# Skewed position scores with the heads innermost and 128 columns, and zero fills ahead of the gathers

### Which function is being tuned?

```python
# t = 1024, h = 4 heads, hd = 16, MAX_REL = 30
final_mat = jnp.clip(rng[None, :] - rng[:, None], -MAX_REL, MAX_REL) + MAX_REL
rel = enc[final_mat]                       # (t, t, d), 61 different rows
...
pos = (rel @ Wpos.T + bpos).reshape(t, t, h, hd)
qk_score = jnp.einsum('bhtd,bhsd->bhts', q + u_bias, k)
pos_score = jnp.einsum('bhtd,tshd->bhts', q + v_bias, pos)
scores = (qk_score + pos_score) / math.sqrt(hd)
attn = jax.nn.softmax(scores, axis=-1)
ctx = jnp.einsum('bhts,bhsd->bhtd', attn, v)
```

### What was edited?

The position scores are written straight into `bias`, with the head as the innermost index, and not into `pad`; `bias` holds 192 columns of four heads for each block, of which the first 128 serve as the padded row (33 columns of padding ahead of the 61 scores, 34 behind). The store takes 128 columns x 4 heads for each position, and the read comes back in four groups of 32 partitions, each 96 columns wide. The corners are now six regions a unit, filled from `pend` (the end values in a tensor of their own) after the store has landed. Every later reader of `bias` takes a head's columns with a step of four elements. On GpSimd the fills of `vt`, `mx`, `wTb` and `lnT` stand ahead of the gathers; the fill of `kst` is done by VectorE early in the kernel. Since `pad` no longer lies under `prob`, waits that protected it go.

```diff
@@ -14,6 +14,7 @@
...
+ONES = 0x3F803F80
 P = 128
@@ -37,17 +38,19 @@
...
 NR = 2 * REL + 1
-HALF = 64
-LPAD = HALF + 1
-PW = 192
 WIN = 192
 EDGE = 32
+LPAD = EDGE + 1
+PW = 128
+SPAN = 3 * EDGE
 NP6 = 96
...
 LAG = 3
+CORNERS = ((32, 64, 0, 32, 0), (64, 128, 0, 64, 0), (96, 128, 64, 96, 0), (0, 64, 128, 192, 1), (64, 96, 160, 192, 1),
+           (0, 32, 96, 128, 1))
 QKG = ((0, 0), (0, 1), (1, 0), (0, 2), (2, 0), (1, 1))
@@ -226,7 +229,7 @@
...
         cdiag = sb("cdiag", [P, KC // 2, E])
-        posb = sb("posb", [P, NH, NR])
+        posb = sb("posb", [P, NR, NH])
         prod = sb("prod", [P, TC, NW, E])
@@ -267,8 +270,7 @@
...
-        pad = probf.rearrange("p (c n h w) -> p c n h w", c=NC, n=TC, h=NH)
-        bias = sb("bias", [P, B, NT, NH, WIN])
+        bias = sb("bias", [P, B, NT, WIN, NH])
         pend = sb("pend", [P, B, NT, NH, 2])
@@ -289,12 +291,12 @@
...
-        ff = [bias[:, b, 0:TC].rearrange("p n h w -> p (n h w)")[:, k * CT:(k + 1) * CT] for b in range(B)
+        ff = [bias[:, b, 0:TC].rearrange("p n w h -> p (n w h)")[:, k * CT:(k + 1) * CT] for b in range(B)
               for k in range(TC * NH * WIN // CT)]
...
         wbc = ((ff[4], ff[5], ff[10], ff[11]), [sb(f"wbc1_{p}", [P, CT])[:] for p in range(NPAIR)])
-        spare = bias[:, 1].rearrange("p n h w -> p (n h w)").bitcast(I32)
+        spare = bias[:, 1].rearrange("p n w h -> p (n w h)").bitcast(I32)
         xrep, xsh = spare[0:V + NW, 0:B * T], spare[0:V + NW, B * T:2 * B * T]
@@ -314,10 +316,16 @@
...
-        def padding(c, at, to, of):
-
-            rows_ = pad[:, c].rearrange("p n h w -> p (n h) w")
-            return rows_[:, :, at:to], rows_[:, :, of:of + 1].to_broadcast([P, TC * NH, to - at])
+        def padding(b, c, at, to, of):
+
+            pad = bias[:, b, c * TC:(c + 1) * TC]
+            return pad[:, :, at:to, :], pad[:, :, of:of + 1, :].to_broadcast([P, TC, to - at, NH])
+
+        def corner(b, c, r, at, to, side):
+
+            ns = slice(c * TC, (c + 1) * TC)
+            far = pend[r, b, ns, :, side].rearrange("p n (o h) -> p n o h", o=1)
+            return bias[r, b, ns, at:to, :], far.to_broadcast([r.stop - r.start, TC, to - at, NH])
@@ -369,15 +377,15 @@
...
                     sp.wait_ge(sem("padmid"), TC * (i + 1))
-                    sp.dma_start(skew[b, ns].rearrange("n h p c -> p (n h) c"),
-                                 pad[:, c].rearrange("p n h c -> p (n h) c")).then_inc(sem(f"skew_out{c}"), 16)
+                    sp.dma_start(skew[b, c], bias[:, b, ns, 0:PW, :].rearrange("p n w h -> p n (w h)")
+                                 ).then_inc(sem(f"skew_out{c}"), 16)
                     if c == 0:
...
                     sp.wait_ge(sem(f"skew_out{c}"), 16 * (b + 1))
-                    for g in range(2):
-                        half = bias[HALF * g:HALF * g + HALF, b, ns].rearrange("p n h w -> p (n h) w")
-                        sp.dma_start(half[:, :, HALF * g:HALF * g + 2 * HALF], skewed(skew, b, ns, g)
-                                     ).then_inc(sem(f"biased{i}"), 16)
+                    for g in range(P // EDGE):
+                        r = slice(EDGE * g, EDGE * g + EDGE)
+                        sp.dma_start(bias[r, b, ns, EDGE * g:EDGE * g + SPAN, :].rearrange("p n w h -> p n (w h)"),
+                                     skewed(skew, b, c, g)).then_inc(sem(f"biased{i}"), 16)
@@ -401,29 +409,26 @@
...
             after(nc.gpsimd.memset(carry[:, 0:1], 0.0), "pool_set", 3)
+            after(nc.gpsimd.memset(vt[:, :, :, :, HD:32], 0.0), "vt_zero", 1)
+            after(nc.gpsimd.memset(vt[:, :, :, :, HD:HD + 1], 1.0), "st_set", 1)
+            after(nc.gpsimd.memset(mx[:], -3.0e38), "st_set", 2)
+            after(nc.gpsimd.memset(wTb[:], 0.0), "wTb_zero", 1)
+            after(nc.gpsimd.memset(lnT[E:P, :], 0.0), "lnT_zero", 1)
             pool.wait_ge(sem("idx"), 1)
...
                                             ).then_inc(sem(f"gathered{n // TC}"), 16)
-            after(nc.gpsimd.memset(lnT[E:P, :], 0.0), "lnT_zero", 1)
-            after(nc.gpsimd.memset(kst[NP6:P, :, :, :], 1.0), "st_set", 1)
-            after(nc.gpsimd.memset(vt[:, :, :, :, HD:32], 0.0), "vt_zero", 1)
-            after(nc.gpsimd.memset(vt[:, :, :, :, HD:HD + 1], 1.0), "st_set", 2)
-            after(nc.gpsimd.memset(mx[:], -3.0e38), "st_set", 3)
-            after(nc.gpsimd.memset(wTb[:], 0.0), "wTb_zero", 1)
             n_corners = 0
...
-                    pool.wait_ge(sem("padmid"), b * NT + (c + 1) * TC)
-                    for g, at, of in ((0, 2 * HALF, LPAD + NR - 1), (1, 0, LPAD)):
-                        r = slice(HALF * g, HALF * g + HALF)
-                        corner = bias[r, b, c * TC:(c + 1) * TC].rearrange("p n h w -> p (n h) w")[:, :, at:at + HALF]
-                        score = pad[r, c].rearrange("p n h w -> p (n h) w")[:, :, of:of + 1]
+                    pool.wait_ge(sem(f"skew_out{c}"), 16 * (b + 1))
+                    pool.wait_ge(sem("far"), b + 1)
+                    for p0, p1, at, to, side in CORNERS:
                         n_corners += 1
-                        after(nc.gpsimd.tensor_copy(corner, score.to_broadcast([HALF, TC * NH, HALF])), "corners", n_corners)
+                        after(nc.gpsimd.tensor_copy(*corner(b, c, slice(p0, p1), at, to, side)), "corners", n_corners)
@@ -514,23 +519,18 @@
...
                     c = k - 5
-                    if b:
-                        act.wait_ge(sem(f"skew_out{c}"), 16 * b)
-                        act.wait_ge(sem("corners"), 2 * (c + 1))
                     for n in range(c * TC, (c + 1) * TC):
                         act.wait_ge(sem("pe_pos"), b * NT + n + 1)
-                        af(pad[:, c, n % TC, :, LPAD:LPAD + NR],
-                           bank[tower_bank(b) + n % 2][:, 0:NH * NR].rearrange("p (h r) -> p h r", h=NH), ACT.Copy, "padmid")
+                        af(bias[:, b, n, LPAD:LPAD + NR, :].rearrange("p r h -> p (r h)"),
+                           bank[tower_bank(b) + n % 2][:, 0:NH * NR], ACT.Copy, "padmid")
                     act.wait_ge(sem("padmid"), b * NT + (c + 1) * TC)
-                    af(*padding(c, 0, LPAD, LPAD), ACT.Copy, "padded")
-                    af(*padding(c, LPAD + NR, PW, LPAD + NR - 1), ACT.Copy, "padded")
+                    af(*padding(b, c, 0, LPAD, LPAD), ACT.Copy, "padded")
+                    af(*padding(b, c, LPAD + NR, PW, LPAD + NR - 1), ACT.Copy, "padded")
...
                 if u == 0 and j == 0:
-                    act.wait_ge(sem("corners"), 2 * UNITS)
-                    for c in range(NC):
-                        act.wait_ge(sem(f"skew_out{c}"), 16 * B)
+                    act.wait_ge(sem("h0"), UNITS)
                 for e in (2 * (STEPS * u + j), 2 * (STEPS * u + j) + 1):
@@ -646,6 +646,7 @@
...
             dve.wait_ge(sem("ld_oh"), 32)
+            link(v.memset(kst[NP6:P, :, :, :].rearrange("p b h t -> p (b h t)").bitcast(U32), ONES))
             v.tensor_scalar(onehot[0:V, :], xrep[0:V, :], iota[0:V, :], None, ALU.is_equal).then_inc(sem("onehot"), 1)
@@ -661,7 +662,7 @@
...
             for h in range(NH):
-                v.tensor_scalar(posb[0:E, h, :], bank[2][0:E, 256:256 + NR], col("bpos", 0, E),
+                v.tensor_scalar(posb[0:E, :, h], bank[2][0:E, 256:256 + NR], col("bpos", 0, E),
                                 c64("heads")[:, h:h + 1], ALU.add, ALU.mult).then_inc(sem("tab"), 1)
@@ -868,7 +869,7 @@
...
                 v.tensor_tensor_reduce(out=junk[:, i % 2, 0:hi - lo], in0=s1024[:, lo:hi],
-                                       in1=bias[:, b, n, h, o:o + hi - lo], scale=1.0, scalar=-3.0e38,
+                                       in1=bias[:, b, n, o:o + hi - lo, h], scale=1.0, scalar=-3.0e38,
                                        op0=ALU.add, op1=ALU.max, accum_out=mx[:, b, n, h, 1:2]).then_inc(sem("mx"), 1)
@@ -1123,13 +1124,13 @@
...
                             last = mm(bank[tower_bank(b) + 3][:, n * 2 * NH:(n + 1) * 2 * NH], qv[:, n * P:(n + 1) * P],
-                                      posb[:, :, 0::NR - 1], start=True, stop=True)
+                                      posb[:, 0::NR - 1, :].rearrange("e f h -> e h f"), start=True, stop=True)
                         last.then_inc(sem("pe_far"), 1)
...
                         mm(bank[tower_bank(b) + n % 2][:, 0:NH * NR], qv[:, n * P:(n + 1) * P],
-                           posb[:].rearrange("e h r -> e (h r)"), start=True, stop=True).then_inc(sem("pe_pos"), 1)
+                           posb[:].rearrange("e r h -> e (r h)"), start=True, stop=True).then_inc(sem("pe_pos"), 1)
@@ -1172,7 +1173,7 @@
...
                 def position(j0, j1, n, at, q0=0, q1=P):
-                    return mm(o[at:at + j1 - j0, n * P + q0 - t0:n * P + q1 - t0], bias[:, b, n, h, j0:j1],
+                    return mm(o[at:at + j1 - j0, n * P + q0 - t0:n * P + q1 - t0], bias[:, b, n, j0:j1, h],
                               ident[:, q0:q1], start=False, stop=True)
```

(25 more changed lines are left out.)

### What did one profiled run look like?

How to read it: one execution, slowest core, us unless ns; L and a number is a source line. 1 busy time by engine, 2 the same in 40 slices (tenths; PEclk the granted TensorE clock), 3 DMA queues, 4 the chain that set the end, 5 groups by cost and what they waited for, 6 DMA issues and landing times.

```text
span 443.2 us, 5282 instructions
## 1 busy us (share of the span) xinstructions
PE 330.1 (74%) x1909; PEld 179.1 (40%) x1909; DVE 238.4 (54%) x677; ACT 179.9 (41%) x292; POOL 85.2 (19%) x88
## 2 busy tenths in 40 slices
PE   3150836752858937667259999999989999999996
PEld 3030313511236822245024544543545355455664
DVE  1565044899448763868544676586675111424411
ACT  0001423032533342236044457557647855636522
POOL 2877777793000110003000000000000000000000
PEclk9999996565887566769655999999999999998969
DMA  5311111100000799507993000000000000000000
GB/s 146 107 26 27 27 27 28 24 15 0 0 3 0 147 234 212 95 0 161 256 223 59 2 1 0 2 1 1 1 1 1 1 1 0 1 13 1 13 13 12
DMA packets 25378, 20.90 MB, mean 47 GB/s; under 512 B 4816, under 2 KB 21540, under 8 KB 25284
## 3 DMA queue, kind: packets, MB, share of 16 engines
q1 hardware_dynamic: 23304, 18.46, 19.0%
q0 software_dynamic: 2048, 2.10, 2.6%
HBM read 12.16 MB, written 8.39 MB: 46 GB/s over the span
## 4 chain that ended last, share of the span: by engine, by line
PE 53%; DVE 18%; DMA 9%; POOL 7%; issue 6%; ACT 5%; SPq 0%; DVEq 0%; ACTq 0%; POOLq 0%
PE ps L1171 10%; POOL prob L407 7%; PE ps L1204 6%; PE ps L1149 6%; PE ps L1175 5%; DMA bias<-skewed 4%; PE ps L1303 4%; DMA skewed<-prob 4%; PE ps L1312 3%; PE ps L1287 3%; PE ps L1087 3%; PE ps L982 2%; DVE rs L628 2%; ACT prob L435 2%; PE ps L1302 1%
## 5 line engine op out<-in xcount | busy, mean ns | idle before, releaser
L435 ACT ACTIVATE prob<-ps 128x512 f32<-128x512 f32 (+1 forms) x144 | 78.4, 571 | 69.1 <-PE ps L1175 45.8
L407 POOL DMA_INDIRECT prob<-in_table,idx x64 | 63.3, 989 | 26.6 <-issue 19.2
L1171 PE MATMUL ps<-qst,kst 99*32 99x32 bf16 (+4 forms) x336 | 63.5, 266 | 3.4 <-ACT prob L435 2.0
L864 DVE TENSOR_REDUCE mx<-ps 128x1 f32<-128x96 f32 (+6 forms) x56 | 36.7, 656 | 40.5 <-PE ps L1149 40.4
L1149 PE MATMUL ps<-kst,qst 96*128 96x512 bf16 x128 | 43.8, 432 | 16.9 <-DMA qst<-query_key_parts 8.9
L1175 PE MATMUL ps<-ident,bias 128*32 128x32 f32 (+1 forms) x352 | 46.6, 242 | 0.0
L866 DVE TENSOR_REDUCE mx<-ps 128x1 f32<-128x864 f32 (+6 forms) x56 | 36.3, 649 | 17.2 <-DMA bias<-skewed 17.0
L1171 PEld LDWEIGHTS ps<-qst,kst 99*32 99x32 bf16 (+3 forms) x336 | 25.7, 99 | 43.9 <-ACT prob L435 14.5
L1204 PE MATMUL ps<-prob,vt 128*32 128x512 f32 x256 | 35.3, 616 | 0.0
L1175 PEld LDWEIGHTS ps<-ident,bias 128*32 128x32 f32 (+1 forms) x352 | 32.5, 146 | 2.8 <-issue 0.7
L1149 PEld LDWEIGHTS ps<-kst,qst 96*128 96x128 bf16 x128 | 10.2, 105 | 42.4 <-DVE mx L870 20.5
(11 more groups left out here) (207 smaller groups left out, 471.1 us busy)
## 6 DMA issues: line engine op xcount, KB each, us to landing
skewed<-prob SPq DMA_DIRECT2D x4, 1536.0 KB, 10.4
bias<-skewed SPq DMA_DIRECT2D x8, 512.0 KB, 7.4
query_key_parts<-part SPq DMA_DIRECT2D x6, 256.0 KB, 2.0
qst<-query_key_parts SPq DMA_DIRECT2D x12, 128.0 KB, 5.4
kst<-query_key_parts SPq DMA_DIRECT2D x12, 128.0 KB, 5.9
prob<-in_table,idx POOLq DMA_INDIRECT x64, 2.5
w<-in_w SPq DMA_DIRECT2D x1, 576.0 KB, 11.0
bias<-in_x SPq DMA_DIRECT2D x1, 544.0 KB
```

What stands on the lines that cost most here:

```text
L407: pool.indirect_dma_start(emb[:, n, k, :], None, a["table"], bass.IndirectOffsetOnAxis(ap=idx[:, k, n:n + 1].bitcast(U32), axis=0)).then_i ...
L435: nc.scalar.activation(out, in_, func, **kw).then_inc(sem(done), 1)
L864: v.tensor_reduce(mx[:, b, n, h, 0:1], s1024[:, 0:lo], AX.X, ALU.max)
L1171: return mm(o[at:at + s1 - s0, q0 - t0:q1 - t0], kst[0:rows_, b, h, s0:s1], qst[0:rows_, b, h, q0:q1], start=True, stop=stop)
```

### What were the times without the change?

| what | before |
|---|---|
| time, median of 3 runs | 448.19 us (444.17 to 455.51) |
| the profiled execution, its span | 443.2 us, mean granted TensorE clock 0.853 |
| busy: PE, DVE, ACT, POOL | 330.1, 238.4, 179.9, 85.2 us |
| chain that ended last, by engine | PE 53%, DVE 18%, DMA 9%, POOL 7%, ACT 5%, issue 6% |
| store of the skewed scores (`skewed<-prob`) | 4 issues of 1,536 KB, median 10.4 us to landing |
| read back (`bias<-skewed`) | 8 issues of 512 KB, median 7.4 us to landing |

### What was predicted before the run?

It took one chain of dependences, not an engine's throughput, to set the time where the change acts: 8.4 + 11 + 1 - 2 - 2 = 16 us off 448.2, so 432, put at 430 for a higher TensorE clock; range 417 to 441.

### What happened to the run time?

The kernel now needs 2.9% more time.

The changed kernel takes 457.54 us, median of 4 runs (455.01 to 458.73), against a median of 449.49 for the kernel before beside it. The ratio is 1.0293, 95% interval 1.0218 to 1.0369: it became slower by 2.9%. Some executions here are slower, most of them at a lower granted clock; ratios with an interval compare the fast ones alone, medians take all runs, so the two can differ by a per cent or so. The kernel before spreads from 441.3 to 458.8 us over all its runs, so differences of a few us are read from the traces.

What follows compares the result with a forecast made beforehand.

Steps and rivals of the forecast that it cites:

- the zero fills: Ahead of the attention: moving GpSimd's constant fills shortens two stretched VectorE operations on the chain, giving back 8.4 us.
- shorter skew waits: Store and read of the position scores: of VectorE's 17.0 us idle for the two reads, 11 should go.
- 1 for padding: Padding of the position scores: shorter padding gives 1 us more.
- the corner copies: Corners of the position scores: six copies instead of two a unit cost about 2 us.
- weight loads with a step of four elements: Position products on TensorE: 352 loads run ahead of their matmuls, most of a slower load hides; charged 2 us.
- one chain of dependences: Where the change acts, dependences set the time, not an engine's throughput; fills and skew lie on that chain.
- The way to the other side: TensorE-bound part: each weight load doubles and shows, 51 us less the 20 won, so 479 us; slower had chance 0.05.
- where 5 was estimated: Skew store: a third smaller, with runs of 2,048 bytes for 768, estimated at 5 us against 7.50.
- where 6 was estimated: Skew read: a quarter smaller, with runs of 1,536 bytes for 512, estimated at 6 us against 10.61.
- VectorE's strided maxima: Scores lie 16 bytes apart where VectorE reads them; named as a point against, without a size of its own.
- TensorE's clock: Fewer idle gaps before the maxima may keep the clock up, putting the likeliest time at 430 instead of 432 us.

### Why was the prediction wrong?

The forecast was 430 us, from 448.2 less 16: 8.4 for the zero fills, 11 for shorter skew waits and 1 for padding, against 2 for the corner copies and 2 for weight loads with a step of four elements. The kernel took 457.5. The main cause is the weight loads with a step of four: they cost 16 to 18 us in the traces and 23 to 25 by the runs' times. The prediction set out from one chain of dependences where the change acts, "not an engine's throughput"; but the new layout also acts in the attention, where TensorE is busy for 97% of the time.

**The step that failed: "most of a slower load should hide, and I charge 2 us".** The weights of the position products are single heads' columns of `bias`; with the heads innermost, neighbouring weights lie 16 bytes apart. In the TensorE-bound attention a load of 128 columns then took 319 ns instead of 192, one of 32 columns 148 instead of 109. The loads of the kernel before within 244 to 345 us:

```profile
L1175 PEld LDWEIGHTS ps<-ident,bias 128*128 128x128 f32 x90 | 13.6, 192 | 1.7
L1175 PEld LDWEIGHTS ps<-ident,bias 128*32 128x32 f32 x158 | 8.1, 109 | 0.0
```

The reading behind the 2 us was that the loads had waited only 2.8 us in all before. But that counts idle time ahead of loads; it says nothing of whether a matmul waits for its load. TensorE's own sequence says it. Timeline of TensorE in the kernel before (start us, us; a line of L1175 or L1176 is a pair of matmuls, each with a load of its own):

```profile
303.88 0.44 PE L1175 MATMUL ps<-ident,bias 128*128 128x128 f32 x2
...
304.29 0.23 PE L1175 MATMUL ps<-ident,bias 128*32 128x32 f32 x2
```

and in the changed kernel:

```profile
301.01 0.68 PE L1176 MATMUL ps<-ident,bias 128*128 128x128 f32 x2
301.62 0.19 PE L1172 MATMUL ps<-qst,kst 99*32 99x32 bf16 x1
301.66 0.29 PE L1176 MATMUL ps<-ident,bias 128*32 128x32 f32 x2
```

A pair with 128 columns grew by 0.24 us, nearly all of the 2 x 127 ns that its loads grew by, and a pair with 32 columns by 0.06 of 0.08. On the timeline of weight loads the two loads of such a pair, which overlap a little, grew together by just those 0.24 us (before, then after):

```profile
303.82 0.30 PEld L1175 LDWEIGHTS ps<-ident,bias 128*128 128x128 f32 x2
...
300.95 0.54 PEld L1176 LDWEIGHTS ps<-ident,bias 128*128 128x128 f32 x2
```

So nothing of the slower load hides in these short products. Whether a product with more columns to move would cover it was not tried. With 64 pairs of the one kind and 112 of the other, all at the higher clock, the step would cost 64 x 0.24 + 112 x 0.06 = 22 us; in the traces the matmuls' line grew by 18.4 and the attention by 16.1, part of it at the lower clock, where the step costs next to nothing (last section).

**The main cause is shown by runs from both sides.** The changed kernel with neighbouring weights, all else as it was, took 432.9 us (0.972 times the kernel before, 0.963 to 0.980). The kernel before with nothing but the step of four in these loads took 471.3 (1.051 times, 1.038 to 1.064). So the step costs 23 us by the ratio of the kernel before with the step, and 25 by the medians of the changed kernel without and with it (432.9 and 457.5), in a term that was put at 2. The cleanest figure is one unit of the attention in which the granted clock was 1.00 in every trace: 35.96 us before, 40.97 in the changed kernel, 35.97 with neighbouring weights, and 40.97 with the step alone in the kernel before. What the runs' times have beyond the 16 to 18 us of the traces stays open; the spread of the executions is of that size. That the kernel without the step took 432.9, near the forecast sum of 432, is in part luck, since the skew gave far less than its 11 us (below).

**The way to the other side was named, and given too little weight.** The prediction's strongest opposite case was this one, each load doubled, 51 us. The direction was right, the size twice too high: loads of 128 columns rose by two thirds and those of 32, the more frequent kind, by a third.

**The fills: right in mechanism.** Filling kst and lnT on GpSimd had held two VectorE operations for 6.96 and 1.85 us. In the changed kernel's timeline of VectorE they take 0.17 us each:

```profile
94.35 0.17 DVE L627 TENSOR_SCALAR rt<-rv 128x8 int32<-128x8 int32 x1
94.56 0.17 DVE L628 TENSOR_SCALAR rs<-rt 128x8 int32<-128x8 int32 x1
```

and the next tower step starts at 99.20 us instead of 106.38, 7.2 earlier for a term of 8.4; the first of the two itself starts 1.27 us later (94.35 for 93.08), which is the difference. Putting the fills back into the kernel with neighbouring weights brought the held operation back, at 6.96 us, and TensorE's first product behind the second skew wait then started 7.5 us later (224.95 for 217.42). The ratio moved from 0.972 to 0.984; these intervals overlap, so some 6 us end to end agree with the term but aren't proven.

**The skew: right in direction, too large.** VectorE's idle time for the reads fell by 4.2 us, not by 11. The second store took 7.66 us where 5 was estimated, though it moves a third fewer bytes in runs of 2,048 instead of 768; the read behind it took 8.20 where 6 was estimated. The 5 us are the old store's 7.50 scaled by its bytes, as if the transfer were alone; but six loads of stacked queries and keys are issued behind the store, and the next half's store behind the read, in the same stretch. Between the second store's issue and the maxima the DMA engines were busy throughout before (DMA share 1.13 in the view, 234 GB/s) and still are after. The view by stretches of the changed kernel (stretch and its length in us, then the engines' busy times; the last three columns are clock, DMA share and GB/s):

```profile
198.46:215.65 17.19, 5.36 (x16) 1.11 (x14) 11.20 (x32) 1.85 (x4) 4.54 (x6) 0.62 1.08 205
```

For the first batch element the chain now runs through the load of stacked queries (7.39 us, until 159.54), so a faster store and read could give no more there. Which of the transfers holds the others up was not tried. The skew alone, with neighbouring weights and the old fills, is worth 1.6% by its ratio of 0.984 (0.971 to 0.997), some 7 us. At TensorE's first product behind the second skew wait its trace is 1.3 us ahead of the kernel before (224.95 for 226.26, at a mean granted clock of 0.74 against 0.78 until there). In the changed kernel that product starts 9.2 us earlier (217.11), of which the fills make 7.2; the terms that act ahead of it had promised 18.4.

**The two small terms.** The padding copies ahead of the first store took 1.20 us on the chain instead of 2.06, close to the 1 us forecast. The corner copies on GpSimd rose from 8.3 to 19.4 us in all, but by the trace no other engine waited for one, so the 2 us charged for them were not paid.

**VectorE's strided maxima: a slower instruction that costs nothing in the attention.** It went from 339 to 477 ns on average, 8.8 us over the 64 of them. Reading neighbouring elements in that instruction alone left the changed kernel at a median of 458.2 us, and the unit named above at 40.97. In the attention VectorE waits for TensorE: the page of the profile has 42.5 us of idle time ahead of its other maxima.

**TensorE's clock: no net gain.** The prediction hoped for fewer gaps ahead of the maxima and a higher clock. From the first maxima of the second batch element to the last attention product the mean granted clock was 0.95 before and 0.96 after. At its start the clock did rise sooner: it was at 0.50, the lower level of 1.2 GHz, from the first maxima until about 244 us before (18 us), and until about 230 us after (13 us), with TensorE busy throughout in both. With neighbouring weights, where the clock rose at the same point, the way from there to the first attention output product took 58.35 us instead of 61.12; but that trace lost 3.4 us again in the third unit, at a clock of 0.93 instead of 1.00.

### What carries over to other kernels?

When a layout change makes a transfer's runs longer, count what the new inner dimension does to every reader behind it, and first of all to the engine that bounds the kernel: here the earlier fills and the new skew gained some 14 us together by the medians, and a step of 16 bytes in 352 small weight loads cost more than that, up to 25. Don't assume that a load hides behind its matmul; read whether it does from the time of the matmul-and-load pair, not from the idle time ahead of the loads. And a helper engine's fill can stop another engine: where an operation on eight elements a row lasts as long as a neighbour's fill, moving the fill is worth a try.

### What did the runs show of the hardware?

A weight load of 128 fp32 columns took 192 ns at a step of 4 bytes between neighbouring elements, 197 at 8 and 319 at 16. VectorE's maxima over fp32 scores show the same at 16 bytes: 339 ns on average at a step of 4 bytes, 477 at 16. The Trainium skill, page "SBUF — State Buffer", section "Door 1: The DMA port swizzle (why `[64,N]` ≈ `[32,N]`)", says that SBUF is read in lines of 16 bytes and that at least two accesses to a line are needed for full speed; the three durations agree. The same section of the Trainium skill gives four fp32 elements as the stride that is free; the 319 ns say that it isn't.

In these traces the slow load shows only at TensorE's higher clock. At the start of the attention, with the granted clock at 0.50, the lower level of 1.2 GHz, in both kernels (226.2 to 231 us before, 217.1 to 222 after), two loads of 128 columns take almost the same time at either step, 0.55 and 0.57 us. Timeline of the weight loads, before and then after:

```profile
228.94 0.55 PEld L1175 LDWEIGHTS ps<-ident,bias 128*128 128x128 f32 x2 [0.17 <-issue]
```

```profile
219.79 0.57 PEld L1176 LDWEIGHTS ps<-ident,bias 128*128 128x128 f32 x2 [0.17 <-issue]
```

GpSimd's fills do not hold every VectorE operation. In the kernel before, two TENSOR_SCALAR operations on 128x8 elements took 1.84 and 6.95 us beside fills of 1.80 and 6.92, while five SCALAR_TENSOR_TENSOR and TENSOR_TENSOR operations of the same size took 0.17 us each beside the next fill, of 0.96 us. Timelines of VectorE and GpSimd:

```profile
93.08 1.84 DVE L627 TENSOR_SCALAR rt<-rv 128x8 int32<-128x8 int32 x1
94.95 6.95 DVE L628 TENSOR_SCALAR rs<-rt 128x8 int32<-128x8 int32 x1
101.93 0.17 DVE L630 SCALAR_TENSOR_TENSOR rt<-rs 128x8 f32<-128x8 f32 x1
...
101.93 0.96 POOL L412 MEMSET vt<- 128x1024 f32 x1
```

With the fills put back, a TENSOR_SCALAR met that fill of 0.96 us and took 0.97.
